# A graph layer with experts: the edge groups' sums taken by ScalarE, low halves of pairs made by VectorE, logits from f16 halves

### What does this kernel compute?

```python
dst, src = stack([src, dst])                         # the array src names the target
agg = jnp.zeros_like(x).at[dst].set(x[src])          # x normalised first
h = jnp.concatenate((x, agg), axis=-1) @ W.T + b
x = x + h
tokens = layernorm(x)
logits = tokens @ router_w.T
probs = softmax(logits); rw, re = top_k(probs, 2); rw = rw / rw.sum(-1)
out = tokens
for e in range(8):
    y = gelu(tokens @ w1[e] + b1[e]) @ w2[e] + b2[e]
    out = out + combine[:, e:e + 1] * y
x = x + out
```

### What was edited?

Six things change. ScalarE takes each group's sums directly from PSUM and scales them, into a buffer of f32 that lies in the space of the last 28 node tiles; so the input's chunks from tile 70 on are loaded after the key stage, in the node stage's queue of stores and loads. VectorE no longer takes the sums, and its small operations in a step stand in another order, as do ScalarE's. In the node stage (not in the key stage) VectorE subtracts the high half from the transposed pair in PSUM, and the second transposition on TensorE and its copy on ScalarE are gone. The router's weights and the turned tiles are split into f16 halves, with three products in place of an f32 one; four PSUM banks hold turned tiles in place of two. The seven additions of a piece in the neighbour stage are one instruction. The third routing stands inside the loop over pieces.

```diff
-        vbuf = one.take([P, NG, T], u16)
...
+        late = Arena(big, T * D * 4)
+        late.at = KEPT * D * 4
+        vbuf = late.take([P, NG, T], f32)
...
-            for c in range(2, len(s_x)):
+            for c in range(2, KEPT // x_chunk):
                 load_x(c)
-            sp.wait_ge(zeroed, 1)
-            sp.dma_start(xs[0:TAIL, T - 1, :], x[(T - 1) * P:N, :]).then_inc(s_x[-1], 16)
...
+                if i == IB + 3:
+                    sp.wait_ge(zeroed, 1)
+                    for c in range(KEPT // x_chunk, len(s_x)):
+                        load_x(c)
+                    sp.dma_start(xs[0:TAIL, T - 1, :], x[(T - 1) * P:N, :]).then_inc(s_x[-1], 16)
...
-            def scale_groups(d):
-                act.wait_ge(last_taken, d + 1)
+            def take_groups(d):
+                act.wait_ge(onehots_used, 2 * d + 2)
+                sums = bank[4][:, 0:2 * TP].bitcast(u16).rearrange("p (g t h) -> p g t h", g=2, h=2)
                 for h in range(2):
                     g = 2 * d + h
-                    v = vbuf[:, ds(g, 1), :].rearrange("p a t -> p (a t)")
-                    last = sc.activation(v.bitcast(bf16), v, ACT.Copy, scale=pow2[:, ds(g, 1)].bitcast(f32))
+                    last = sc.activation(vbuf[:, ds(g, 1), :].rearrange("p a t -> p (a t)"), sums[:, h, 0:T, 1], ACT.Copy,
+                                         scale=pow2[:, ds(g, 1)].bitcast(f32))
                 last.then_inc(scaled, 1)
...
+                ahead = groups and (not known or d + 2 < PA)
+                if ahead:
+                    adid.start(before_pairs + 3 * d)
+                    adid.done(sums(d + 2, k))
+                if not groups and (not known or d + 1 < T // 2):
+                    deviation(d + 1, 1 - k)
                 if groups:
-                    adid.start(4 + 2 * d)
-                    last = squares(d + 1, 1 - k)
-                    if not known or d + 2 < PA:
-                        last = sums(d + 2, k)
-                    adid.done(last)
-                    adid.settle()
-                    root(1 - k)
-                elif not known or d + 1 < T // 2:
-                    deviation(d + 1, 1 - k)
-                if groups and (not known or d >= 1):
-                    scale_groups(d - 1)
+                    take_groups(d)
                 if not known or 0 <= i + 1 < T // 2:
                     take_high(i + 1, 1 - k, known and i + 1 < 2)
-                if known and d == ND - 1:
-                    scale_groups(d)
+                if ahead:
+                    adid.settle()
+                if not known or d < T // 2:
+                    act.wait_ge(ln_ready, d + 1)
+                if ahead:
+                    means(k)
+                    adid.settle()
                 if not known or d < T // 2:
                     normalise(d, k)
-                if groups and (not known or d + 2 < PA):
-                    means(k)
+                if ahead:
+                    adid.done(squares(d + 2, k))
                     adid.settle()
+                    root(k)
                 if not known or i >= 0:
                     take_products(i, k, known and i < 2)
                 if groups and (not known or i >= 0):
                     take_self(i, k)
-                if not known or 0 <= i + 1 < T // 2:
+                if groups and (not known or i + 1 >= 0):
...
-                if not known or 0 <= i + 1 < T // 2:
+                if groups and (not known or i + 1 >= 0):
                     node_rest(i + 1, 1 - k, known and i + 1 < 1)
...
+            def turn(m):
                 n, first, more = TURNED[m]
-                pe.wait_ge(ttc_ready, m + 1)
-                for h in range(more):
-                    t = first + h
-                    to = bank[LBANK[t // RG]][:, t % RG * E:(t % RG + 1) * E]
-                    for c in range(2):
-                        last = mm(to, tT[:, m % 2, h * D + c * P:h * D + (c + 1) * P], rws[:, c, :],
-                                  start=(c == 0), stop=(c == 1))
-                last.then_inc(lg_ready, 1)
-            for m, (n, first, more) in enumerate(TURNED):
-                if m >= 2:
-                    pe.wait_ge(ttc_ready, m - 1)
+                if m >= 4:
+                    pe.wait_ge(ttl_ready, m - 3)
                 for h in range(more):
                     t = first + h
                     pe.wait_ge(t_ready, t + 1)
                     for c in range(2):
-                        last = nc.tensor.transpose(bank[m % 2][:, h * D + c * P:h * D + (c + 1) * P],
+                        last = nc.tensor.transpose(bank[TBANK[m % 4]][:, h * D + c * P:h * D + (c + 1) * P],
                                                    t32[:, n % 2, t - PIECES[n][0], c * P:(c + 1) * P], ident[:, :])
                     last.then_inc(tt_ready, 1)
-                if m >= 1:
-                    logit(m - 1)
-            logit(len(TURNED) - 1)
+            def logit(m):
+                n, first, more = TURNED[m]
+                pe.wait_ge(ttl_ready, m + 1)
+                for h in range(more):
+                    t = first + h
+                    to = bank[LBANK[t // RG]][:, t % RG * E:(t % RG + 1) * E]
+                    k = 0
+                    for c in range(2):
+                        for a, w in ((tTh, 0), (tTh, 1), (tTl, 0)):
+                            last = mm(to, a[:, m % 4, h * D + c * P:h * D + (c + 1) * P], rwh[:, w, c, :],
+                                      start=(k == 0), stop=(k == 5))
+                            k += 1
+                last.then_inc(lg_ready, 1)
+            early = turned(3 * RG)
+            for m in range(4):
+                turn(m)
+            for m in range(4, early):
+                logit(m - 4)
+                turn(m)
+            for m in range(early - 4, early):
...
+            def low_pair(i, k):
+                dve.wait_ge(xh_ready, i + 1)
+                dve.wait_ge(g_ready, i - 1)
+                ve.tensor_tensor(xl[:, k, :], bank[k][:, :], xh[:, k, :], ALU.subtract).then_inc(xl_ready, 1)
...
             def edge_step(d, k, base):
                 known = isinstance(d, int)
+                more = not known or d < ND - 1
                 did.start(base)
                 high_products()
-                if not known or d < ND - 1:
+                early_reciprocal(d, k)
+                if more:
                     dve.wait_ge(onehots_ready, d + 1)
-                    high_onehots(d + 1)
-                layer_norm(d, k, True)
+                    first_high(d + 1)
+                    second_high(d + 1)
+                dve.wait_ge(vec_done, base + 1)
+                early_mean(d, k)
+                if more:
+                    did.settle()
+                    weigh_high()
                 if known and d == 0:
                     linear_weights()
                 if known and d == 1:
                     edge_keys()
-                if known and d == ND - 1:
+                if more:
+                    for h in range(2):
+                        dve.wait_ge(onehots_used, 2 * d + 1 + h)
+                        low_onehots(d + 1, h)
+                    did.settle()
+                else:
                     dve.wait_ge(scaled, ND - 1)
-                    did.done(ve.tensor_reduce(latest, vbuf[:, 0:NG - 2, :].bitcast(bf16).rearrange("p g t -> p t g"),
-                                              AX.X, ALU.max))
-                else:
-                    dve.wait_ge(onehots_used, 2 * d + 1)
-                    low_onehots(d + 1, 0)
-                dve.wait_ge(onehots_used, 2 * d + 2)
-                take_groups(d)
-                if not known or d < ND - 1:
-                    low_onehots(d + 1, 1)
+                    did.done(ve.tensor_reduce(latest, vbuf[:, 0:NG - 2, :].rearrange("p g t -> p t g"), AX.X, ALU.max))
...
+            def low_turned(upto):
+                while low_turned.done < upto:
+                    m = low_turned.done
+                    n = TURNED[m][2]
+                    dve.wait_ge(ttc_ready, m + 1)
+                    if m >= 4:
+                        dve.wait_ge(lg_ready, m - 3)
+                    ve.tensor_tensor(tTl[:, m % 4, 0:n * D], bank[TBANK[m % 4]][:, 0:n * D], tTh[:, m % 4, 0:n * D],
+                                     ALU.subtract).then_inc(ttl_ready, 1)
+                    low_turned.done += 1
...
-                for s in range(more):
-                    last = ve.tensor_tensor(xs[:, first + s, :], xs[:, first + s, :], pg[:, n % 2, s, :], ALU.add)
-                step(last)
+                step(ve.tensor_tensor(xs[:, of, :], xs[:, of, :], pg[:, n % 2, 0:more, :], ALU.add))
...
+                if n >= 1:
+                    low_turned(turned(first) - 1)
                 dve.wait_ge(std_ready, T // 2 + n + 1)
                 step(ve.reciprocal(rstd[:, of], std[:, of]))
                 ve.scalar_tensor_tensor(nmr[:, of], mv[:, of, 0], -1.0, rstd[:, of], ALU.mult, ALU.mult
```

(132 more changed lines are left out.)

1 line of the change is left out of this document (removed).

### What does the profiler show before the change?

One profiled execution on the slowest core, in us unless ns is written; L12 is line 12 of the kernel. 1 busy time (PEld: TensorE's weight loads), 2 busy tenths in 40 slices (PEclk: granted clock), 3 DMA queues, 4 the chain that ended last, 5 costly groups with the idle time before them and its releaser, 6 DMA issues.

```text
span 1011.0 us, 28671 instructions
## 1 busy us (share of the span) xinstructions
PE 858.7 (85%) x9348; PEld 790.3 (78%) x9348; DVE 846.2 (84%) x1920; ACT 645.1 (64%) x1691; POOL 485.4 (48%) x528
## 2 busy tenths in 40 slices
PE   0488888888888999918988945899999999999997
PEld 0477777777777999818988923799899999999986
DVE  6999999999986788546777698689899998899886
ACT  1345565555545766516665614788888888888885
POOL 9000000000017767757777100577777777777774
PEclk9789999999998999965555559899999999999999
DMA  6970000000015665546657464222233222322230
GB/s 190 299 242 32 21 31 21 31 21 21 31 33 172 202 193 166 150 142 211 210 177 210 140 7 8 70 86 83 86 84 89 82 87 88 91 87 89 79 79 12
DMA packets 79117, 104.87 MB, mean 104 GB/s; under 512 B 22502, under 2 KB 64447, under 8 KB 78900
## 3 DMA queue, kind: packets, MB, share of 16 engines
q0 software_dynamic: 21408, 54.87, 19.2%
q1 hardware_dynamic: 57620, 48.74, 17.6%
HBM read 63.14 MB, written 44.01 MB: 106 GB/s over the span
## 4 chain that ended last, share of the span: by engine, by line
PE 54%; DVE 27%; issue 8%; POOL 5%; ACT 3%; DMA 2%; DVEq 1%; POOLq 0%; ACTq 0%
PE bank L931 14%; PE bank L945 13%; DVE arena L1042 9%; PE bank L753 7%; DVE arena L1029 6%; PE bank L776 6%; PE bank L834 5%; PE bank L845 3%; PE bank L899 2%; POOL out L511 2%; PE bank L788 2%; PE bank L797 2%; POOL arena L500 1%; POOL arena L496 1%; ACT arena L678 1%
## 5 line engine op out<-in xcount | busy, mean ns | idle before, releaser
L484 POOL DMA_INDIRECT arena<-key_rows,cid x98 | 94.0, 959 | 308.4 <-DVEq L1137 271.8
L931 PE MATMUL bank<-arena,w1s 128*128 128x128 f16 x3000 | 190.0, 220 | 3.5 <-issue 2.8
L500 POOL DMA_INDIRECT arena<-tok_rows,gidx x125 | 138.1, 1105 | 104.5 <-DVE gidx L1305 66.5
L931 PEld LDWEIGHTS bank<-arena,w1s 128*128 x3000 | 178.7, 99 | 7.8 <-issue 6.0
L945 PE MATMUL bank<-w2s,arena 128*128 x1500 | 184.0, 273 | 0.7 <-DVE arena L1316 0.7
L717 ACT ACTIVATE arena<-bank,b1s 128x128 f32<-128x128 f32 x500 | 143.0, 368 | 36.5 <-PE bank L931 35.2
L511 POOL DMA_INDIRECT out<-arena,gidx x125 | 133.2, 1066 | 68.2 <-issue 46.5
L945 PEld LDWEIGHTS bank<-w2s,arena 128*128 128x128 f16 x1500 | 141.5, 98 | 15.1 <-DVE arena L1316 0.9
L753 PE MATMUL bank<-arena 125*128 125x100 bf16 x1600 | 83.2, 215 | 75.7 <-DVE arena L1042 75.7
L753 PEld LDWEIGHTS bank<-arena 125*128 125x128 bf16 x1600 | 79.4, 101 | 84.6 <-DVE arena L1042 46.6
L776 PE MATMUL bank<-wgs,arena 128*128 128x256 f16 x1176 | 145.4, 275 | 0.0
(11 more groups left out here) (211 smaller groups left out, 1482.8 us busy)
## 6 DMA issues: line engine op xcount, KB each, us to landing
agg_rows<-arena SPq DMA_DIRECT2D x49, 256.0 KB, 2.2
tok_rows<-arena SPq DMA_DIRECT2D x13, 896.0 KB, 5.0
big<-x SPq DMA_DIRECT2D x6, 1792.0 KB, 15.1
arena<-w SPq DMA_DIRECT2D x16, 256.0 KB, 3.9
arena<-tok_rows,gidx POOLq DMA_INDIRECT x125
out<-arena,gidx POOLq DMA_INDIRECT x125, 2.7
big<-x SPq DMA_DIRECT2D x1, 1664.0 KB
arena<-key_rows,cid POOLq DMA_INDIRECT x98
```

Of the source, the lines that this page charges most:

```text
L484: gp.indirect_dma_start(er[:, b % 2, s, :], None, key_rows, bass.IndirectOffsetOnAxis(cid[:, t:t + 1], 0)).then_inc(er_full[b % 2], 16)
L500: gp.indirect_dma_start(xg[:, j % DEPTH, :], None, tok_rows, bass.IndirectOffsetOnAxis(gidx[:, j:j + 1], 0)).then_inc(xg_full[j % DEPTH], 16)
L931: last = mm(bank[2 + u % 2][:, at:at + P], parts[x, w, c, f], a[:, u % 4, c * P:(c + 1) * P], start=(n == 0), stop=(n == 5))
```

### How fast was the old version?

| | |
|---|---|
| time, median of 3 | 1013.29 us (1010.75 to 1014.05) |
| the profiled execution | 1012.97 us, span 1011.0 us, clock 0.895 |
| busy: TensorE, VectorE, ScalarE, GpSimd | 858.7, 846.2, 645.1, 485.4 us |
| the f32 logits (L834), 392 matmul records | 84.9 us busy |
| the neighbour stage's transpositions (L845), 196 | 55.2 us busy |
| the maximum over the groups (L1081), one | 8.42 us |

### What was expected?

VectorE was taken to bound the key stage, and TensorE the node and neighbour stages until VectorE takes over. 1013 - 12 (key) - 3 (node, 8 less a 5 us stall) - 8 (neighbour 4, routing 4) = 990 us, range 973 to 1005.

### Did it help?

Run time stayed within half a per cent, up by 0.46%.

The changed kernel took 1017.62 us (median of 21 runs, 1013.48 to 1020.0), the kernel before 1013.17 us (21 runs, 1008.86 to 1016.32). The ratio is 1.0046, with a 95% interval of 1.0034 to 1.0058: slower by about half a per cent. The profiled execution has a span of 1016.6 us where the one before had 1011.0.

What follows compares the result with a forecast made beforehand.

Steps and rivals of the forecast that it cites:

- The key stage: Edge-key stage, paced by VectorE: sums' read-out (0.36 us) leaves it, short waits filled; 0.5 us per pair, 12 us off.
- The node stage without the burst: Node stage: TensorE saves 1.4 us a pair, VectorE gets a 0.65 us subtraction and becomes the limit; 8 us counted.
- The stall by the late load: Node stage: 28 tiles of x, 3.7 MB, loaded ahead of aggregate stores in the same queue; 5 us taken off the gain.
- The neighbour stage: Neighbour stage: cheaper logit matmuls relieve TensorE; 50 subtractions, 32 us, make VectorE the limit; 4 us gained.
- The routing moved into the loop: Neighbour stage: the third routing moves ahead of the end; 4 us gained.
- The strongest way to the other side: Late x load holds up stores and key gathers 20 us, subtractions stretch neighbour stage 10: about 1023 us; slower given 0.09.

### Why was the prediction wrong?

The forecast was 990 us, from 973 to 1005, with 0.85 for faster. Measured were 1017.62 us against 1013.17, slower by a factor of 1.0046 (1.0034 to 1.0058). (Below, the node stage runs from GpSimd's first key gather to its first neighbour gather, and the neighbour stage from there to the indices of the experts' tiles.) The main cause: the change gave 12.9 us in the key stage, and lost more in the next two. A burst of loads in the node stage's queue cost 11.4 us, which left that stage 6.1 us longer. The neighbour stage became 11.8 us longer, by VectorE's added subtractions and by one long addition that held up GpSimd's gathers. With the burst alone spread over the stage the kernel took 1004.17 us, and with the neighbour stage alone put back whole (f32 logits, seven additions, routing behind the loop) 1004.24 us.

- **The key stage: right.** The forecast took 12 us off, by a read-out of 0.36 us and short waits that leave VectorE. A step went from 10.47 to 9.94 us, and the stage delivered 12.9 us sooner (299.1 to 286.2 us). How much of it is the read-out and how much the new order was not tried.
- **The node stage without the burst: right for the pairs, less for the stage.** The forecast had TensorE lose 1.4 us a pair and VectorE become the limit, for 8 us; it took 0.65 us for a subtraction, and 0.66 was measured. With the loads spread TensorE fell from 40.0 to 31.7 of 40 us, VectorE rose from 33.6 to 38.4, and the pairs were through 8.4 us sooner (133.9 to 125.5 us from the first key gather to the last store of sums). The stage went from 136.3 to 131.0 us, a gain of 5.3: GpSimd's key gathers took 129.7 us from first to last as before (129.4), and only its 5.8 us of waiting for that last store could go. The forecast left this out.
- **The stall by the late load: mechanism right, size wrong.** The forecast took 5 us for it. It cost 11.4 us: 142.4 us for the stage against 131.0 with the same bytes sent as one pair after each store. About 3.5 MB went into the queue at once, at 307.2 us, and the weight transfers and stores behind it waited (one transfer of weights was waited for for 10.0 us, where the median from issue to landing is 4.0); TensorE then stood idle for 8.6 us in one piece, and GpSimd for 12.0. The forecast knew the order of the queue and the DMA share of 0.65, but not that the burst would keep the DMA engines nine tenths busy or more for some 17 us on end (310 to 327 us), while stores and weights are buffered for two steps of about 5 us.
- **The neighbour stage: the step that failed.** The forecast took TensorE, busy for 36.8 of 40 us, as the limit there. VectorE's 50 subtractions were to fill its free time and make it the limit, and the stage was to gain 4 us, with 4 more for the routing. It lost 11.8. The spare 10 of 40 us were not free to spend: between 440 and 560 us VectorE had waited 22.2 us for gathers and 13.9 for ScalarE. With seven additions as before, the subtractions left it 93% busy (480 to 560 us). Its delays then came back, as neighbour buffers freed late (GpSimd waited 6.9 us for them) and as a longer end. With the same matmuls and without the subtractions the stage took 191.1 us, with them 201.3; the whole kernel 1004.6 and 1013.5 us.
- **TensorE was busy there, but relieving it was worth nearly nothing.** Before the change the gathers took 126.7 us from the first's start to the last's, and 97 steps of 1.25 us are 121.3, so GpSimd alone came within 5.4 us of that. With TensorE's busy time in that stretch cut from 100.1 to 55.0 us and no subtractions, the gathers still took 126.0 us, and the whole stage 191.1 in place of 193.0.
- **The one addition in place of seven: not seen at all.** It makes VectorE's own part shorter (2.02 us in place of 2.44), but a gather that starts under it ends only 0.8 us after it: 1.8 to 2.5 us in place of 0.95, 13 times. In the changed kernel GpSimd was busy for 106.6 us with its gathers, in place of 94.0, and waited for no buffer. Seven additions again gave only 3.5 us of the stage (204.8 to 201.3), and 4.1 us of the time, since the subtractions then set the pace: the two losses cover one another in part.
- **The routing moved into the loop, counted for 4 us: no gain seen.** It was not tried alone. It moves VectorE's work to another place on VectorE, in a stage where VectorE was by then the limit. From the last gather's start to the indices the kernel before took 66.3 us and the changed one 68.6; without the subtractions it was 65.1, so the moved routing and the halves' matmuls together gave 1.2 us there at most.
- **The strongest way to the other side** was put at 1023 us, by just these two: loads that hold up stores by 20 us and subtractions that stretch the neighbour stage by 10. Both happened, at 11.4 and 8 to 10 us. The mechanisms were listed, but a slower kernel was given 0.09 and the same time 0.06, and for half a per cent slower both are far too low. The held-up gathers stood in neither sum.

### What carries over to other kernels?

When work is moved from a busy engine to another, compare the other engine's new total not with the stage but with what the stage's slowest feeder takes; here that was GpSimd, issuing one gather every 1.25 us, and the relief of TensorE had nothing to land in. Leave room as well: 112 us of VectorE's work beside 121 us of gathers stretched them to 132. A transfer of megabytes does not belong at once into a queue that carries small just-in-time stores: the same bytes, one piece behind each store, were worth 13 us. A count of idle tenths on an engine is not free time if its waits are for data that then has to be worked on at once. And the parts of a change are worth measuring one by one: the key stage's and, with spread loads, the node stage's were gains. Both of them with the old neighbour stage were not run together; by the differences measured, 13.4 us off 1004.2 by time or 11.4 by stage, an estimate is 991 to 993 us.

### What did the runs show of the hardware?

- A gather on GpSimd that starts while VectorE adds two f32 tiles from SBUF ends about 0.8 us after the addition, in all 13 cases: 1.83 to 2.52 us under one of 2.02 us, against 0.95 alone. The addition does not get longer by it, nor by a gather that runs when it starts. `BATCH_NORM_STATS2` and the subtractions out of PSUM did not hold it: gathers beside them stayed at 0.94 to 0.95 us.
- The smallest transfer of a burst was slow to issue: the last tile's 84 KB took 6.66 us in SyncE's queue, behind 3.5 MB whose two transfers had taken 3.68 us together.
- TensorE's granted clock in the neighbour stage stayed at or near its lower level, 1.2 GHz: 0.50 when it was busy for 36.8 of 40 us with f32 matmuls, and 0.50 to 0.54 when it was busy for 18 to 19 of 40. It fell there from 1.00 while TensorE idled around the stage's start, for 20.7 us in the kernel before and 23.0 in the changed one. With its work in the gathers' stretch cut from 100.1 to 55.1 us the mean clock there was 0.51, against 0.50 before.
